# A decoder layer's attention loop: the value mix placed ahead of the projections, its output copied one step earlier

## What was changed

In TensorE's loop the value mix of step n-1 moves from behind the q and k projections to directly behind the scores. ScalarE and VectorE take the two halves of its output in the same step n, where they took them in step n+1.

```diff
@@ ScalarE
-            for n in range(FIRST_STEP, STEPS + 2):
-                if 0 <= n - 2 < STEPS:
-                    take_o_hi(n - 2)
+            for n in range(FIRST_STEP, STEPS + 1):
+                if 0 <= n - 1 < STEPS:
+                    take_o_hi(n - 1)
                 if 0 <= n + 1 < STEPS:
                     exponentials(n + 1)
                 for u in valued_at(n):
@@ VectorE
                 if 0 <= n + 1 < STEPS:
                     subtract_max(n + 1)
-                if 0 <= n - 2 < STEPS:
-                    take_o_lo(n - 2)
+                if 0 <= n - 1 < STEPS:
+                    take_o_lo(n - 1)
                 for u in projected_at(n - 1):
                     sum_squares(u, 1)
                     mean_square(u)
@@ TensorE
             for n in range(FIRST_STEP, STEPS + 2):
                 if 0 <= n + 1 < STEPS:
                     scores(n + 1)
+                if 0 <= n - 1 < STEPS:
+                    mix_values(n - 1)
                 for u in valued_at(n):
                     project_v(u)
                 for u in turned_tile(n):
                     turn_rows(u)
                 for u in projected_at(n):
                     project_qk(u)
-                if 0 <= n - 1 < STEPS:
-                    mix_values(n - 1)
                 for w in summed_at(n):
                     project_wo(w)
```

## The computation

```python
# x: (32, 100, 512)
def _L0_attn_ref(x, wq, wk, wv, wo, q_scale, k_scale):
    q = jnp.einsum('bse,ehd->bshd', x, wq)
    k = jnp.einsum('bse,ehd->bshd', x, wk)
    v = jnp.einsum('bse,ehd->bshd', x, wv)
    qn = rms_norm(q, q_scale)
    kn = rms_norm(k, k_scale)
    scores = jnp.einsum('bqhd,bkhd->bhqk', qn, kn)
    attn = jax.nn.softmax(scores, axis=-1)
    out = jnp.einsum('bhqk,bkhd->bqhd', attn, v)
    return jnp.einsum('bqhd,hde->bqe', out, wo)

x = x + _L0_attn_ref(_layernorm(x, axis=-1), ...)
x = x + _L0_xattn_ref(_layernorm(x, axis=-1), ctx_512, ...)
x = x + _L0_ffn_ref(_layernorm(x, axis=-1), ...)
```

## Where the time went without the edit

| | before |
|---|---|
| median of 3 runs | 2677.93 us |
| the profiled execution: time, span | 2676.86 us, 2674.9 us |
| PE busy | 2485.7 us (93%) |
| VectorE busy | 1789.8 us (67%) |
| ScalarE busy | 1159.9 us (43%) |
| GpSimd busy | 875.5 us (33%) |
| share of the chain that ended last | PE 77%, DVE 14%, issue 4%, ACT 2% |
| mean granted TensorE clock | 0.975 |

### Its profile

How to read it: one execution, slowest core, us unless ns; L and a number is a source line. 1 busy time by engine, 2 the same in 40 slices (tenths; PEclk the granted TensorE clock), 3 DMA queues, 4 the chain that set the end, 5 groups by cost and what they waited for, 6 DMA issues and landing times.

```text
span 2674.9 us, 46484 instructions
## 1 busy us (share of the span) xinstructions
PE 2485.7 (93%) x16390; PEld 1335.1 (50%) x16390; DVE 1789.8 (67%) x4037; ACT 1159.9 (43%) x2370; POOL 875.5 (33%) x801
## 2 busy tenths in 40 slices
PE   6889999999999999999769999989989989989998
PEld 3445455455544554444344464454454455455466
DVE  7788777777777777777475575665665665665554
ACT  4444444444444444444334434434534433443523
POOL 2333333333333333333123323323322422422413
PEclk9999999999999999999869999999999999999999
DMA  5677677776676678796320001001001001000000
GB/s 151 143 160 179 136 154 156 171 167 143 161 167 146 154 158 184 165 189 153 112 70 10 16 1 36 16 1 36 12 6 36 4 13 36 1 16 24 7 16 7
DMA packets 454606, 235.14 MB, mean 88 GB/s; under 512 B 388328, under 2 KB 391016, under 8 KB 454376
## 3 DMA queue, kind: packets, MB, share of 16 engines
q1 hardware_dynamic: 454376, 232.07, 37.1%
HBM read 78.66 MB, written 32.77 MB: 42 GB/s over the span
## 4 chain that ended last, share of the span: by engine, by line
PE 77%; DVE 14%; issue 4%; ACT 2%; POOL 1%; DMA 1%; SPq 0%; DVEq 0%; ACTq 0%; POOLq 0%
PE ps L1363 21%; PE ps L1364 21%; PE ps L1365 21%; DVE mem L1197 2%; PE ps L1496 2%; PE ps L1497 2%; PE ps L1498 2%; DVE mem L1201 2%; PE ps L1506 1%; PE ps L1510 1%; PE ps L1508 1%; PE ps L1549 1%; PE ps L1594 1%; PE ps L1568 1%; POOL mem L647 1%
## 5 line engine op out<-in xcount | busy, mean ns | idle before, releaser
L1363 PE MATMUL ps<-mem 128*128 128x512 f16 (+6 forms) x3924 | 1208.4, 327 | 83.5 <-issue 34.6
L1364 PE MATMUL ps<-mem 128*128 128x512 f16 (+6 forms) x3924 | 1221.9, 326 | 0.0
L1365 PE MATMUL ps<-mem 128*128 128x512 f16 (+6 forms) x3924 | 1205.4, 326 | 0.0
L1363 PEld LDWEIGHTS ps<-mem 128*128 128x128 f16 (+3 forms) x3924 | 408.3, 104 | 408.7 <-issue 102.1
L1365 PEld LDWEIGHTS ps<-mem 128*128 128x128 f16 (+3 forms) x3924 | 409.3, 104 | 313.9 <-issue 13.1
L1364 PEld LDWEIGHTS ps<-mem 128*128 128x128 f16 (+3 forms) x3924 | 411.3, 105 | 301.8 <-issue 13.2
L697 POOL TENSOR_TENSOR mem<-mem 128x500 f32<-128x500 f32 (+1 forms) x231 | 270.4, 1171 | 360.3 <-ACT mem L928 200.3
L647 POOL TENSOR_TENSOR mem<-mem 128x8 f32<-128x8 f32 x100 | 163.8, 1638 | 524.8 <-DVE mem L1000 524.8
L1319 DVE TENSOR_TENSOR mem<-mem 128x500 f16<-128x500 f32 (+1 forms) x231 | 144.4, 648 | 190.2 <-ACT mem L910 186.2
L659 POOL TENSOR_TENSOR mem<-mem 100x400 f16<-100x400 f32 x128 | 164.3, 1283 | 174.7 <-ACT mem L799 174.7
L711 POOL TENSOR_TENSOR mem<-mem 100x400 f32<-100x400 f32 x128 | 108.0, 855 | 341.2 <-DVE mem L1211 341.2
(11 more groups left out here) (122 smaller groups left out, 3191.3 us busy)
## 6 DMA issues: line engine op xcount, KB each, us to landing
x<-mem SPq DMA_DIRECT2D x100, 256.0 KB, 3.0
mem<-x SPq DMA_DIRECT2D x75, 256.0 KB, 3.4
mem<-in_x SPq DMA_DIRECT2D x50, 256.0 KB, 3.6
mem<-x SPq DMA_DIRECT2D x12, 1000.0 KB
mem<-mem SPq DMA_DIRECT2D x32, 200.0 KB
out<-mem SPq DMA_DIRECT2D x6, 1000.0 KB
mem<-in_wq SPq DMA_DIRECT2D x4, 1024.0 KB, 6.9
mem<-in_wk SPq DMA_DIRECT2D x4, 1024.0 KB, 7.2
```

The source lines that it names most:

```text
L1363: pe.matmul(out_ap, ah, bh, start=(i == 0), stop=False)
L1364: pe.matmul(out_ap, ah, bl, start=False, stop=False)
L1365: mm = pe.matmul(out_ap, al, bh, start=False, stop=(i == len(pairs) - 1))
```

## Expected

The prediction took TensorE to set the attention stage's pace nearly everywhere, so the change could only close gaps. Its terms, 4.5 + 5 - 2, made about 7 us less: 2671 us, range 2660 to 2684.

## Timing with the edit

Run time went up by 0.72%.

| | before | after |
|---|---|---|
| median (runs) | 2677.93 us (5) | 2698.35 us (5) |
| lowest to highest | 2676.86 to 2683.73 us | 2691.79 to 2704.05 us |
| ratio, 95% interval | 1 | 1.0072, 1.0051 to 1.0093 |
| span of the profiled execution | 2674.9 us | 2696.6 us |
| end of the attention stage's last output projection | 1300.1 us | 1322.6 us |

The kernel became slower by 0.7%, some 20 us. All of it lies in the attention stage: from its last output projection to the end of the span it is 1374.8 us before and 1374.0 us after.

A forecast was written before the change was run, and what follows sets the result against it.

The forecast's parts named there:

- TensorE sets the pace, and the move can only close gaps: Attention stage: TensorE busy 586 of 600 us from 360 to 960 us; the change removes no work, only closes gaps.
- The k projection's wait for its bank, 4 to 5 us won: From 60 to 360 us, 9 stalls of 19.2 us (L1008); the mix fills part, winning 4 to 5 us.
- The wait for the low half of the previous output, 5 us won: From 1250 us on, 7 stalls of 9.8 us (L1054); output taken a step earlier, about half, 5 us, real gain.
- The transposed probabilities, charged with 2 us: Ahead of the mix: needed some 8 us sooner in a full step, a few us of slack; 2 us charged for late ones.
- The middle's waits for nothing shown, which were to stay: Middle of the attention stage: 23.8 us of TensorE waits for nothing shown, probably transfers, expected to stay.
- The rival, about 2700 us by a stall of ScalarE's exponential: ScalarE waits for the mix before its exponential; late transposes cost 1 us in a third of 128 steps; slower: 0.16.

## Review

### Why the prediction was wrong

The forecast was 2671 us, faster by 7; measured were 2698.35 us, slower by 20 (ratio 1.0072, 1.0051 to 1.0093).

**The main cause.** The value mix needs the values of its batch, placed by transfers that SyncE's queue issues in program order. In the queue they stand behind the transpose of the probabilities, which waits for GpSimd, and behind the transposes of q and k, 2.2 us of issuing each in the median. Over the 100 tiles of the stage they were issued 7.4 us after the values were whole in the median, and 9.9 us for one tile near 440 us. In the old order three projections stood between the scores and the mix and covered this. In the new order the mix waited for them 27 times, 39.1 us in all, and the time at 1.2 GHz in the attention stage rose from 44.4 to 68.3 us. With the mix reading held values in place of placed ones, which leaves the values out of the computation, the new order took 2669.82 us, 0.9955 of the kernel before on the same chip (2681.77 us), and the old order, treated the same way, 2683.01 us. With the whole computation there, the placements issued one step sooner and nothing else changed, the new order took 2677.83 us, 0.9982 of the kernel before, and no wait for placed values was left.

**TensorE sets the pace, and the move can only close gaps.** The first half is right. The second is the step that failed: a block moved ahead of others also comes sooner to its own inputs. The mix has three, the transposed probabilities, the placed values and the free bank. The prediction looked at two.

**The k projection's wait for its bank, 4 to 5 us won.** The mechanism is right. In the changed kernel the wait fell from 23.0 to 13.0 us over the stage, but in the kernels without the new waits it fell less: 19.9 us with the values placed sooner, and 20.3 us with held values, where the old order with held values has 22.2. So the order alone gave some 2 to 3 us.

**The wait for the low half of the previous output, 5 us won.** It vanished in the changed kernel, 11.8 us to none, as forecast; that half of it would be real gain is not shown, as no run separates it. The copies taken a step sooner were needed: with the mix behind the v projection and the copies left where they were, this wait was 104.3 us and the time 2756.22 us.

**The transposed probabilities, charged with 2 us.** The wrong transfer. They had landed 1.2 us or more ahead in 26 of the 27 late mixes. The term for transfers should have been 39.1 us, and for the placed values. The trace of before held what was needed: for one tile the placement was issued at 445.66 us and landed at 451.59, with the scores at 447.65 and the mix at 455.99. Moved to just behind the scores, the mix would have stood at about 448.3, some 3.3 us ahead of the landing; in the changed kernel it waited 3.31 us there. The same reading of every mix of that trace, an estimate, gives 32 late placements, 46.9 us in all, and one late set of probabilities; measured were 27 and 39.1 us. Two readings of the charge itself were off without deciding it: the 4.4 us to landing is a median over the transposes of q and k too, while those of the probabilities alone take 3.3 us, and the scores said to come near 725 us start at 722.5. With the placements out of the way the probabilities were late by 5.5 us in 3 waits (held values) and 7.9 us in 2 (placed sooner), more than the 2 us charged.

**The middle's waits for nothing shown, which were to stay.** They are waits of the scores for transposes of q and k, and they moved with the order: over the stage 34.6 us before, 25.3 in the changed kernel, 38.2 with the values placed sooner.

**No term for the clock.** The prediction summed idle time alone. The waits of the attention stage grew by 8.0 us, but the added time at 1.2 GHz cost about another 12.0 us, an estimate (half of 68.3 - 44.4), more than the waits grew by. The busy time of the stage's 7972 matmuls grew by 14.1 us. The Trainium skill, TensorE: Matmul & The Clock Gate, section "HAM oscillation — how this bites in real kernels", describes matmul loops whose waits on transfers drop the clock to half, so that a wait costs more than its length. The trace agrees: after a wait of 1.84 us and in one of 3.31 us, which ended at 448.65 us, the clock fell, and from 447 to 455 us its mean granted share was 0.57.

**The rival, about 2700 us by a stall of ScalarE's exponential.** The figure was close by luck, the path was not. Its own terms, 1 us in a third of the 128 steps, are 43 us and lead to about 2720, not 2700. In the changed kernel the exponential started 2.1 us behind the scores in the mean of steps 40 to 95, before 1.9; and with the placements sooner, ScalarE waited for the mix as long as ever (174.5 us against 187.2) while the time fell by some 24 us (1.0072 to 0.9982 of before). The mechanism exists: with the mix one projection later the exponential started 3.6 us behind the scores and the kernel took 2724.41 us.

**What the order is worth without the new wait.** 13 us with held values on both sides, 4 us (0.9982, 0.9969 to 0.9996) with the real ones placed sooner. The difference is not taken apart; part of it is that the scores wait 38.2 us for transposes of q and k in place of 28.4, with the placements now ahead of these in the queue.

### What to carry to other kernels

Before a block is moved ahead, list every input that it waits for, transfers too, and read for each how long before the block's present start it lands. Where that is less than the length of what the block jumps over, the difference is the wait to come: for the tile above 4.4 us of lead against 7.7 us jumped over, so 3.3 us. An in-order queue that issues many kinds of transfers is itself an engine with a position in the critical chain: put a transfer where its data is ready, not behind one that waits for the longest chain. And price a new gap of TensorE with the clock that follows it.

### What the runs showed of the hardware

Issuing a transfer took a large part of its time. The transposes of q and k in after (issue time on the queue in ns, least, median and most; then from issue to landing in us), and the transfers that place values:

```profile
L537 SPq DMA_TRANSPOSE mem<-mem x124: 1772/2161/6411, 29.6 to 1288.7; - x124
...
DMA to landing us min/median/max: 4.3/4.5/8.6
...
L548 SPq DMA_DIRECT2D mem<-mem x224: 548/773/1315, 52.8 to 1306.3; - x112
```

The median from issue to landing was 4.5 us, of which 2.16 us held SyncE's queue; one transfer of a placement held it 0.77 us, and the last of a tile landed 3.0 us after its issue began. The Trainium skill, DMA: Bandwidth & Descriptors, section "Issuing engines are not separate DMA queues", says that issuing from several engines only saves the sequencer's time for starting a transfer, usually small beside the transfer. Here that time was not small: 48% for a q and k transpose.

The kernel's time is more sensitive to the latency of the softmax chain than TensorE's share of 93% suggests. With ScalarE's exponential put ahead of its copy of the mix's output, the probabilities were whole 9.9 us behind the scores in place of 8.4, and the kernel took 2761.54 us. TensorE's waits grew by 43.6 us against the changed kernel, 31.7 of them on transfers (placed values 39.1 to 50.3, transposes of q and k 25.3 to 45.8), and its time at 1.2 GHz in the stage from 68.3 to 109.2 us.
